# Two-layer attention and experts: one 512-column mask product per unit, wider query and key reloads, blank fills moved

## What was changed

The mask for the maximum is added by one product of 512 columns per unit, which comes first, with the identity as weights and a second copy of the mask (`mask_q`, queries on the partitions) as the moving side; before, four products of 128 columns came after the scores, with the mask as weights. The copy is loaded and cast in the prologue. Queries and keys are reloaded by three transfers of 32 partitions instead of six of 16; for this the keys' first part is spilled twice. The second half of the heads of the queries is reloaded after the row of maxima. The blank rows are no longer written between phases but at the start of each expert in the first layer's expert loop, from wider tiles of zeros that GpSimd makes ahead of the loop.

```diff
-    K_LOADS = (6 * 16, 7 * 16)
-    K_SPILLS = (3 * 16, 4 * 16)
+    K_LOADS = (3 * 16, 4 * 16)
+    K_SPILLS = (4 * 16, 5 * 16)
...
-                    for g, part in enumerate(PARTS[1]):
-                        sp.dma_start(dst[DH * g:DH * (g + 1), :, :],
-                                     k_scratch[r, ds(i, 1), part, :, :, :].rearrange("c d h t -> d (c h) t")
+                    for g, slot in enumerate(K_PAIRS):
+                        sp.dma_start(dst[2 * DH * g:2 * DH * (g + 1), :, :],
+                                     k_scratch[r, ds(i, 1), slot:slot + 2, :, :, :].rearrange("c a d h t -> (c a d) h t")
                                      ).then_inc(sem, 16)
...
+            pool.wait_ge(at[0]["oT_ps"], NTOK // P)
             pool.wait_ge(at[0]["row_stored"], B * 16)
             pool.wait_ge(s["pads_made"], 1)
+            pool.memset(zeros, 0.0).then_inc(s["blanks_made"], 1)
+            pool.memset(blanks[:, :, 0:XW], 0.0).then_inc(s["blanks_made"], 1)
+            pool.iota(blanks[:, :, XW].bitcast(I32), pattern=[[0, BLANKS]], base=NTOK, channel_multiplier=1
+                      ).then_inc(s["blanks_made"], 1)
...
+                    if not l:
+                        pe.matmul(sc_a[v % 2], ident_b[:, :], mask_q[:, 2 * half_:2 * half_ + 2, ds(mask_keys, CH)],
+                                  start=True, stop=False)
                     for t in range(2):
                         columns = slice((2 * half_ + t) * P, (2 * half_ + t + 1) * P)
                         last = pe.matmul(sc_a[v % 2][:, t, :], q_a[0:rows, h, columns], k_max[0:rows, h, :],
-                                         start=True, stop=bool(l))
-                        if not l:
-                            for c in range(KT):
-                                last = pe.matmul(sc_a[v % 2][:, t, c * P:(c + 1) * P],
-                                                 mask0[:, ds(mask + c, 1), columns].rearrange("p c t -> p (c t)"),
-                                                 ident_b[:, :], start=False, stop=(c == KT - 1))
+                                         start=bool(l), stop=bool(l) or t == 1)
...
+                def queries_in(b, half_):
+                    heads = slice(half_ * (H // 2), (half_ + 1) * (H // 2))
+                    for g, slot in enumerate(Q_PAIRS):
+                        act.dma_start(q_stack[b % 2][2 * DH * g:2 * DH * (g + 1), heads, :],
+                                      q_scratch[b % B, slot:slot + 2, :, heads, :].rearrange("a d h t -> (a d) h t")
+                                      ).then_inc(z[f"q_stacked_{half_}"], 16)
...
-                    for half_ in range(2):
-                        heads = slice(half_ * (H // 2), (half_ + 1) * (H // 2))
-                        for g, part in enumerate(PARTS[0]):
-                            act.dma_start(q_stack[row_k % 2][DH * g:DH * (g + 1), heads, :],
-                                          q_scratch[row_k % B, part][:, heads, :]).then_inc(z[f"q_stacked_{half_}"], 16)
+                    queries_in(row_k, 0)
...
                     act.dma_start(q_stack[row_a % 2][ROW_MAX:ROW_END, :, :], mT[:, :]).then_inc(z["max_rows"], 16)
+                if row_k is not None:
+                    queries_in(row_k, 1)
...
-                    if l == 0:
-                        act.dma_start(slot_rows[1].rearrange("(p e) n -> p e n", e=E1
-                                                             )[:, row_c * (E1 // B):(row_c + 1) * (E1 // B), :],
-                                      blank[:, :].unsqueeze(1).to_broadcast((P, E1 // B, XW + 1))
-                                      ).then_inc(s["blank_filled"], 16)
-                        for table in side:
-                            act.dma_start(tokens(table, row_c), blank[:, 0:D].unsqueeze(1).to_broadcast((P, TT, D))
-                                          ).then_inc(s["blank_filled"], 16)
...
             kept0(0)
+            act.wait_ge(s["blanks_made"], 3)
             for e in range(E0):
                 n, before = steps_of_expert(act, e)
+                act.dma_start(slot_rows[1].rearrange("(p e) n -> p e n", e=E1)[:, e * BLANKS:(e + 1) * BLANKS, :], blanks
+                              ).then_inc(s["blank_filled"], 16)
+                for table in side:
+                    act.dma_start(table[e * T:(e + 1) * T, :].rearrange("(p t) n -> p (t n)", p=P), zeros
+                                  ).then_inc(s["blank_filled"], 16)
```

More of the change, by code:

```diff
@@ L16 @@
 P = 128
-PARTS = (0, 0, 1, 1, 0, 2), (0, 1, 0, 1, 2, 0)
+Q_SLOTS = (1,), (2,), (0,)
+K_SLOTS = (0, 2), (1,), (3,)
+Q_PAIRS = 1, 1, 0
+K_PAIRS = 0, 1, 2
 ROW_NEG, ROW_MAX, ROW_END = 96, 99, 102
@@ L80, in build @@
     N_WEIGHTS = 2 * 4 + 2 + 2
-    K_LOADS = (6 * 16, 7 * 16)
-    K_SPILLS = (3 * 16, 4 * 16)
+    K_LOADS = (3 * 16, 4 * 16)
+    K_SPILLS = (4 * 16, 5 * 16)
     Q_SPILLS = 3 * 16
-    Q_LOADS = 6 * 16
+    Q_LOADS = 3 * 16
     UNITS = 2 * H
@@ L103, in build @@
         q_scratch = nc.dram_tensor("q_scratch", (B, 3, DH, H, T), BF16).ap()
-        k_scratch = nc.dram_tensor("k_scratch", (B, NCH, 3, DH, H, CH), BF16).ap()
+        k_scratch = nc.dram_tensor("k_scratch", (B, NCH, 4, DH, H, CH), BF16).ap()
         key_scratch = nc.dram_tensor("key_scratch", (B, NCH, 3, CH), BF16).ap()
@@ L142, in build @@
         act1 = fore[:, 9216:11264].rearrange("p (k t) -> p k t", k=SHK)
+        mask_q = fore[:, 10240:12288].bitcast(BF16).rearrange("p (t s) -> p t s", t=TT)
         down_s = fore[:, 11264:12288].rearrange("p (k n) -> p k n", k=SHK)
@@ L206, in build @@
         pad_to = work[:, 3648:3648 + 2 * E0].rearrange("p (s e) -> p s e", s=2)
+        BLANKS = E1 // E0
+        blanks = work[:, 4096:4096 + BLANKS * (XW + 1)].rearrange("p (e n) -> p e n", e=BLANKS)
+        zeros = ot[:, 0:2, :].rearrange("p g t -> p (g t)")
         over = work[0:1, 3680:3680 + E0 * (NTOK // P // 2 - 1)].rearrange("o (e j) -> o e j", e=E0)
@@ L248, in build @@
         s = sems("""consts_in weights_in bv_spread bias_ps bias_made tables_made half_made waits_passed consts_made
-            masks_in active_made active_ps mask_made row_ps info_made table_filled prologue_step
+            masks_in mask_q_made active_made active_ps mask_made row_ps info_made table_filled prologue_step
             gate_ready pair_ready silu_ready act_ready y_ready y_added shared_in
@@ L252, in build @@
             wcol0_staged wcol0_ready idx0_ready out0_ready experts0_added
-            blank_filled xgT_ps xgT_kept egu_ps esilu_ready eact_ready
+            blank_filled blanks_made xgT_ps xgT_kept egu_ps esilu_ready eact_ready
             ey_ps ey_ready""")
@@ L423, in _ @@
                  a["mask0T"].rearrange("(c p) t -> p c t", p=P), s["masks_in"])
+            load(work[:, 6400:7424].bitcast(U32).rearrange("p (t s) -> p t s", t=TT),
+                 a["mask0"].rearrange("(t p) s -> p t s", p=P), s["masks_in"])
             load(work[0:B * NCH, 1024:1024 + CH].bitcast(I32),
@@ L514, in scores @@
                             for part in range(3):
-                                sp.dma_start(k_scratch[r + 2, ds(i, 1), part, :, :, :].rearrange(
-                                    "c d (m h) t -> h d (c m) t", m=KD), k_parts[:, part, :, :]).then_inc(z["k_spilled"], 16)
+                                for slot in K_SLOTS[part]:
+                                    sp.dma_start(k_scratch[r + 2, ds(i, 1), slot, :, :, :].rearrange(
+                                        "c d (m h) t -> h d (c m) t", m=KD), k_parts[:, part, :, :]).then_inc(z["k_spilled"], 16)
                             if l:
@@ L526, in scores @@
                             for part in range(3):
-                                sp.dma_start(q_scratch[row_q % B, part].rearrange("d (m h) t -> h d m t", m=KD),
+                                slot = Q_SLOTS[part][0]
+                                sp.dma_start(q_scratch[row_q % B, slot].rearrange("d (m h) t -> h d m t", m=KD),
                                              q_parts[:, part, :, :]).then_inc(z["q_spilled"], 16)
@@ L734, in scores, with scores_for_maximum @@
                 rows = ROW_MAX if l else ROW_NEG
-                def scores_for_maximum(base, mask, h, half_):
+                def scores_for_maximum(base, mask_keys, h, half_):
                     v = 2 * h + half_
@@ L904, in scores @@
                 with pe.Fori(0, n) as i:
-                    mask = pe.snap(chunk_of(pe, first, i) * KT) if first is not None else None
+                    if first is not None:
+                        chunk = chunk_of(pe, first, i)
+                        mask, mask_keys = pe.snap(chunk * KT), pe.snap(chunk * CH)
+                    else:
+                        mask = mask_keys = None
                     if row_a is not None:
@@ L925, in scores @@
                             for half_ in range(2):
-                                scores_for_maximum(base_a, mask, h, half_)
```

(8 more changed lines are left out.)

## The program it belongs to

```python
# layer 1 of 2 (l = 0 in the kernel): a mask of 512 queries x 1024 keys, the same for all rows
att = einsum('bhqd,bhkd->bhqk', qh, kh) / sqrt(DH)
att = where(mask[None, None, :, :], att, -inf)
att = softmax(att, axis=-1)
x = x + einsum('bhqk,bhkd->bhqd', att, vh)... @ wo.T
x = x + ffn(layernorm(x))        # 8 experts, 2 per token
# layer 2 of 2 (l = 1): a mask over the keys of each row, biases
x = x + attention(layernorm(x), ctx, mask[b, 0, 0, :])
x = x + ffn(layernorm(x))        # 64 experts, 8 per token, capacity 128, and a shared expert
```

## Baseline

| stretch (us) | what runs | TensorE busy of 52.7 us | granted clock | DMA share | GB/s |
|---|---|---|---|---|---|
| 579.7 to 632.4 | first layer's attention, across the start of a phase | 31.85 | 0.77 | 0.84 | 181 |
| 685.1 to 737.8 | first layer's attention, inside a phase | 44.67 | 0.93 | 0.29 | 79 |
| 948.6 to 1001.3 | first layer's experts | 49.21 | 1.00 | 0.53 | 89 |
| 1949.9 to 2002.6 | second layer's experts | 42.28 | 1.00 | 1.08 | 302 |

### One profiled run, no edit

The page is one execution under the profiler, slowest core; times in us unless marked ns, Lnnn a source line. Parts: engine busy times, 40 slices in busy tenths (PEclk is TensorE's granted clock), DMA queues, the critical chain, the costliest instruction groups (busy, mean ns, idle before and its releaser), DMA issues. The chain is left out here.

```text
span 2107.7 us, 29908 instructions
## 1 busy us (share of the span) xinstructions
PE 1397.8 (66%) x7998; PEld 894.4 (42%) x7998; DVE 886.0 (42%) x2547; ACT 656.2 (31%) x1214; POOL 697.0 (33%) x636
## 2 busy tenths in 40 slices
PE   0457577495964872899952467797797778556870
PEld 0244344253542532777731234444344434325660
DVE  6154363452634532233321555475574564222330
ACT  0113233141421340322211144364463445302220
POOL 0010102020220123544521111073463544575672
PEclk9768797787977996999976688998898999877995
DMA  2363636638287246555535643655726713206988
GB/s 85 76 117 66 111 65 158 109 96 166 71 181 150 80 122 192 108 84 89 84 78 127 123 80 70 124 149 138 162 69 114 156 33 100 88 11 198 303 128 161
DMA packets 165562, 243.51 MB, mean 116 GB/s; under 512 B 26653, under 2 KB 138955, under 8 KB 159274
## 3 DMA queue, kind: packets, MB, share of 16 engines
q1 hardware_dynamic: 95066, 140.82, 26.7%
q10 hardware_dynamic: 32176, 53.26, 13.5%
q0 software_dynamic: 38176, 47.72, 12.0%
HBM read 146.02 MB, written 134.76 MB: 133 GB/s over the span
## 5 line engine op out<-in xcount | busy, mean ns | idle before, releaser
L1425 DVE TENSOR_REDUCE mxu<-sc 128x2 f32<-128x512 f32 x512 | 330.6, 687 | 448.4 <-PE sc L749 274.5
L1147 ACT ACTIVATE work<-yy 128x512 f32<-128x512 f32 x512 | 279.7, 596 | 570.9 <-PE yy L761 358.3
L745 PE MATMUL sc<-k_max,q_stack 96*128 96x256 bf16 (+1 forms) x1024 | 231.3, 296 | 333.3 <-DMA k_exp<-k_scratch 139.3
L647 POOL DMA_INDIRECT slot_rows<-xw_row,slots x320 | 313.4, 979 | 115.6 <-issue 95.1
L745 PEld LDWEIGHTS sc<-k_max,q_stack 96*128 96x128 bf16 (+1 forms) x1024 | 98.1, 104 | 432.7 <-issue 305.8
L758 PE MATMUL yy<-q_stack,k_exp 102*128 102x512 bf16 x512 | 190.2, 410 | 23.3 <-DMA q_stack<-mT 17.5
L611 POOL TENSOR_TENSOR rstd_front<-var_front,half 128x4 f32<-128x4 f32 x16 | 16.4, 1027 | 425.6 <-DVE var_front L1344 425.6
L659 POOL MEMSET ot<- 128x2048 f32 x16 | 28.9, 1805 | 369.9 <-PE sc L991 369.9
L674 POOL DMA_INDIRECT row_table<-work,idx x72 | 111.1, 1543 | 109.6 <-DVE work L1662 99.2
L749 PE MATMUL sc<-ident_b,mask 128*128 128x128 bf16 x1024 | 138.6, 234 | 0.0
L772 PE MATMUL mm<-work,v_now 128*32 128x512 f32 x1024 | 133.1, 603 | 3.8 <-ACT work L1147 2.4
(11 more groups left out here) (241 smaller groups left out, 2227.7 us busy)
## 6 DMA issues: line engine op xcount, KB each, us to landing
q_stack<-q_scratch ACTq DMA_DIRECT2D x192, 128.0 KB, 10.8
q_scratch<-fore SPq DMA_DIRECT2D x48, 256.0 KB
k_max<-k_scratch SPq DMA_DIRECT2D x96, 128.0 KB, 7.0
k_exp<-k_scratch SPq DMA_DIRECT2D x96, 128.0 KB, 14.9
fore<-in_w SPq DMA_DIRECT2D x32, 384.0 KB, 5.3
slot_rows<-blank ACTq DMA_DIRECT2D x8, 1284.0 KB, 27.9
work<-slot_rows SPq DMA_DIRECT2D x64, 160.5 KB, 3.8
work<-slot_rows SPq DMA_DIRECT2D x37, 265.0 KB, 3.1
```

Of the source, the lines that this page charges most:

```text
L647: pool.indirect_dma_start(out=slot_rows[l], out_offset=bass.IndirectOffsetOnAxis(ap=slots[b % 2][:, t, k:k + 1].bitcast(U32), axis=0), in_ ...
L745: last = pe.matmul(sc_a[v % 2][:, t, :], q_a[0:rows, h, columns], k_max[0:rows, h, :], start=True, stop=bool(l))
L1147: act.activation(probs[:, h % RING, c, :], sc_b[c], ACT.Exp).then_inc(z["exp_done"], 1)
L1425: dve.tensor_reduce(mxu[:, 2 * (v % 2):2 * (v % 2) + 2, v // 2], sc_a[v % 2], AX.X, ALU.max).then_inc(z["a_read"], 1)
```

## Forecast, written ahead of the run

The change was expected to act in three stages, chiefly by shortening TensorE's waits for keys at phase starts. The terms summed as 2108.6 - 49 - 70 - 14 + 7 + 25, about 2008 us, range 1945 to 2075.

## On the chip

New time over old: 0.9342, so faster.

The changed kernel takes 1972.57 us (median of four runs, 1969.1 to 1982.19), the kernel before beside it 2112.7 us. The ratio is 0.9342, with a 95% interval of 0.9293 to 0.9392: faster by 6.6%. The prediction was 2008 us with a range of 1945 to 2075. The profiled execution has a span of 1969.4 us.

A forecast was written before the change was run, and what follows sets the result against it.

The forecast's parts named there:

- TensorE waits for the keys at the start of each phase: Attention phases: TensorE waits about 20 us for the exponential product's keys in each first-layer phase, 13 us in the second layer.
- The fills cost some 7 us a phase, 49 us: First layer's attention: blank fills issued on ScalarE's queue between phases cost 7 us in seven phases; removing them saves 49 us.
- Half the issues and the earlier maxima take 5 us off each of fourteen phases, 70 us: Both layers' attention: half as many reload issues and earlier maximum's rows cut the wait about 5 us in fourteen phases, 70 us.
- The mask product gives nothing: Attention's mask addition: one 512-column product gains nothing, since four 128-column pieces are already as cheap and their weight loads hidden.
- Shorter idle time spares part of the stretch at half clock, 2 us in each of seven phases, 14 us: After the phase-start waits: shorter idle time spares part of the half-clock stretch, perhaps 2 us in seven phases, 14 us.
- A mask load, a cast and three GpSimd instructions add 7 us: Prologue and ahead of the experts: a mask load and cast plus three GpSimd instructions add 7 us together.
- The fills slow the first expert loop by 25 us: First expert loop: 2.3 MB of fills per expert slow one or two units each, near row loads close to the path; 25 us.
- If it ends slower: the fills' issue holds ScalarE 20 us per expert: First expert loop: fills' issue holds ScalarE 20 us for each of eight experts, adding 160 us, about 2165 us; slower 0.04.

## Looking back

### Why the prediction was right in direction and range, and where its steps failed

The main cause is the width of the query and key reloads. With reloads of 16 neighbouring partitions put back alone, the kernel took 2126.4 us instead of 1972.6, so the width carries 153.8 us, and everything else in the change together slows it a little (2126.4 us against 2111.3 for the kernel before beside it). TensorE begins no phase before both key reloads have landed. While it waits, the DMA engines are fully busy; they moved 137 GB/s before and 240 GB/s after. What matters is which partitions a transfer writes: with six transfers per set again, of the same size and from the same addresses, but to 16 partitions that lie six apart, the kernel took 1961.3 us and that stretch moved 232 GB/s.

The Trainium skill, SBUF — State Buffer, section "Door 1: The DMA port swizzle", states that DMA bandwidth depends on how many of 16 ports the partitions reach; by its table 16 neighbours reach 4, 32 neighbours 8, and these sixteen 13 (in four of the six copies) or 14 (in two). The runs agree that 16 neighbours are the slow case (140 GB/s against 240 and 232, in stretches that other transfers share). They do not show 13 ports ahead of 8 in GB/s, but the spread transfers left the engines busy only 0.86 of the time, against 1.00. No trace here shows a port.

Point by point:

- **TensorE waits for the keys at the start of each phase, and that is what the change shortens.** Right. The first layer's wait fell from 139.3 to 64.0 us over seven phases. With narrow reloads alone put back, it was 137.2 us.
- **The fills cost some 7 us a phase, 49 us, read from the difference between the two layers' waits.** Wrong, in the mechanism. With the fills alone put back between the phases, the wait was 62.5 us over seven phases (64.0 with the fills in the expert loop), the first attention stage grew by 19 us and the expert loop shrank by 24: moving them gained nothing. Nor did they lengthen the old waits, which stayed at 137.2 us with narrow reloads and no fills. The layers differ for another reason, visible in the trace of before: at the end of most second-layer phases TensorE still has the shared expert to do while the keys load. One such phase (start us, us, engine, line, op, tiles):

```profile
1412.64 0.60 PE L758 MATMUL yy<-q_stack,k_exp 102*128 102x512 bf16 x2
1413.52 1.98 PE L884 MATMUL sc<-xnT,mask 128*128 128x512 f32 x4 [0.28 <-ACT work L1127]
1415.34 1.88 PE L892 MATMUL sc<-xnT,mask 128*128 128x512 f32 x4
1417.15 1.92 PE L772 MATMUL mm<-work,v_now 128*32 128x512 f32 x16
1419.01 7.17 PE L900 MATMUL sc<-fore 128*128 128x256 f32 x32
```

  From the last scores (1412.64) to the transposes at 1428.27 lie 15.6 us, most of them filled with work, and the wait behind them is 8.35 us. In the first layer only the values' product of 1.92 us and two short ones stand there, and the wait was about 20 us. The second layer shows both cases: its first two such waits, which have no shared expert ahead of them, were 17.13 and 24.70 us, and the five that have one were 8.35 to 11.59 us. No run took the shared expert out.
- **Half the issues and the earlier maxima take 5 us off each of fourteen phases, 70 us.** Size and reason both wrong, and the largest miss. The wait for the second set of keys fell by 10.3 us a phase (143.7 us over the fourteen), and the wide reloads gave 153.8 us. They did so not by fewer issues: the changed kernel with six transfers of 32 neighbouring partitions in place of three took 1968.8 us. Putting both halves of the queries ahead of the maxima again cost 6.3 us between medians, with overlapping ranges.
- **The mask product gives nothing.** Right within the noise: with the four pieces put back the kernel took 1976.5 us. A pair of units takes 0.88 us now and took 0.90.
- **Shorter idle time spares part of the stretch at half clock, 2 us in each of seven phases, 14 us.** The direction is seen: the mean granted clock rose from 0.847 to 0.876. In the one phase compared, the granted clock stayed at 0.50 (1.2 GHz) for 9.0 us behind the wait before (598.3 to 607.3 us) and for 5.8 us after (523.4 to 529.2 us). What this is worth over the whole kernel was not isolated.
- **A mask load, a cast and three GpSimd instructions add 7 us.** Not seen as such: the first scores come 4.7 us earlier, at 113.6 instead of 118.3 us. With narrow reloads put back, the mask load and cast still there, they come at 117.5 us, so the prologue's part costs nothing that shows and the faster first reloads give 3.9 of the 4.7. The three GpSimd instructions were not tried alone.
- **The fills slow the first expert loop by 25 us, since they delay the row loads that stand close to the path.** Right in size, wrong in the path. The loop takes 253.1 us with the fills and 228.7 with them back between the phases. But the row load lands in 3.2 us either way. What lands late is the scatter of finished rows: at most 10.3 us after its issue instead of 5.5. VectorE waits for it, and TensorE for VectorE. TensorE's idle time in the loop grows from 16.0 to 32.7 us, and its products take 7.7 us longer at a granted clock of 0.94 instead of 0.99. That the size came out is luck.
- **If it ends slower: the fills' issue holds ScalarE 20 us per expert.** It did not happen. In the expert loop the issue of one expert's first fill and of its other two takes 0.33 to 0.35 and 1.25 to 1.93 us, as here:

```profile
778.34 0.34 ACTq L1250 DMA_DIRECT2D slot_rows<-work  x1
778.71 1.30 ACTq L1253 DMA_DIRECT2D side<-ot  x2
```

  The trace of before holds both cases. The issue of a phase's last two fills held ScalarE 18.5 to 21.5 us in the five phases that issue query reloads ahead of them on the same queue, and 4.8, 2.6 and 2.6 us in the last three, which have none to issue:

```profile
582.11 20.15 ACTq L1208 DMA_DIRECT2D side<-blank  x2
```

```profile
789.25 2.63 ACTq L1208 DMA_DIRECT2D side<-blank  x2
```

  So the long hold goes with the reloads ahead of the fills and not with the fills alone. The wider blank tiles also cut the packets, 17328 on this queue against 30640 with the old fills put back, for the same 53.26 MB; what that is worth was not tried alone.

So it is partly luck that the total lay within the range, because errors opposed each other. The reloads and the clock behind them were put at 84 us together, where the width gave 153.8. The fills' absence between the phases was credited with 49 us, where the first attention stage gave 19.

### What to carry to other kernels

Where a wait ends on a DMA, read GB/s beside the busy share of the DMA engines. Full engines at a low rate, as here at 137 GB/s where 240 was possible, say that the form of the transfer may cost more than its bytes. A copy into 16 neighbouring partitions is a case to look for. Two copies laid side by side in HBM and loaded as one, or a row order that spreads each copy over the partitions, cured it here without moving fewer bytes. And a difference between two stages is not the price of the one thing in which they were meant to differ: look first at what work stands ahead of the wait in each. A transfer that is moved to another stage can delay one there that nobody priced, as the fills did with the scatter of finished rows; ask of every transfer beside it who waits for it.

### What the runs showed of the hardware that was not expected

- Full DMA engines moved 131 to 141 GB/s at the start of a phase with reloads to 16 neighbouring partitions, 223 to 240 with 32 neighbours (in three or in six transfers, at a busy share of 0.94 to 1.00), and 220 to 232 with 16 partitions six apart, there at a busy share of 0.86 and 0.87.
- The transfers spread six apart land fastest (4.8 us against 8.7 with three wide ones for the second set of keys), but the first layer's wait stays at 66.4 us over seven phases, close to the 64.0 of three wide ones: the issue of the two sets now takes 4.0 and 4.1 us instead of 1.4 and 1.3. The kernel is 11 us faster all the same between medians, with ranges that overlap. Transfers issued behind the keys land earlier (the context rows `fore<-in_ctxT` in 6.3 us instead of 12.3, and TensorE waits for them 33.8 us instead of 43.7); that this makes up the 11 us is not shown.
- 2.3 MB of fills per phase on a second queue did not lengthen the wait for the keys (62.5 us over seven phases, 64.0 without them), although they were in flight beside them (issued from 525.1 us, keys landed by 531.9). Why was not tried.
- The same amount of fills in the expert loop, also on ScalarE's queue, did lengthen another wait: a scatter issued by GpSimd landed after up to 10.3 us instead of 5.5.
